# Linked vector chains divided into single steps, all steps laid out anew, and one group of loads moved ahead of another

## What was changed

Linked runs are divided into steps with places of their own: the quantisation of layer 1's inputs and hidden values (13 or 16 steps and a last one), its weight scales (11 steps), the two parts of a layer norm's statistics, of the mean square, of the rotary sum on GpSimd, of normalising by the sums, of the addition and the clip, and the routing (6 steps and 3). Each step waits for the one before it. The two halves' inputs get separate columns in the scratch tile. All places are new, and so are most numbers of filling matmuls. Five loads of layer 2 (0.6 MB) are issued ahead of layer 1's (3.1 MB). `PLACES` is cut to a few rows.

```diff
+BINADES, INPUT_LEVELS, SCALES = 13, 16, 11
@@ transformer_steps
-        us(t + 1.65, "quantise_input3", h)
+        levels3(t + 1.65, h, INPUT_LEVELS)
+        us(t + 1.651, "quantise_input3", h)
...
-        us(t + 19.35, "quantise_hidden3", odd)
+        levels3(t + 19.35, HALVES + odd, INPUT_LEVELS)
+        us(t + 19.351, "quantise_hidden3", odd)
@@ PLACES
-    "query_weights_high": (81,),
-    "weights4_high": (221,),
-    "weights4_low": (225,),
-    "keys_values4": (104, 115),
-    "quantise_input3": (247, 293),
-    "hidden3": (273, 284, 315, 323),
-    "quantise_hidden3": (287, 324),
+    "query_weights_high": (44,),
+    "weights4_high": (47,),
+    "weights4_low": (100,),
+    "keys_values4": (118, 122),
+    "quantise_input3": (296, 380),
+    "hidden3": (307, 326, 392, 418),
+    "quantise_hidden3": (354, 450),
@@ FILL
-    ("context_rows", 0, 0): 1, ("ln_features", 2, 1): 8, ("input3", 1): 15, ("maxima", 4, 0): 19, ("features", 0, 0, 0): 5,
-    ("features", 0, 1, 0): 5, ("features", 2, 1, 1): 11, ("features", 3, 0, 1): 7, ("project", 3, 0, 1, 0): 6,
-    ("project", 3, 1, 2, 1): 5, ("features", 3, 1, 2): 6, ("turn_x3",): 4, ("turn_probs3",): 5, ("turn_xn3",): 10,
+    ("context_rows", 0, 0): 4, ("turn2", 0, 0): 5, ("input3", 1): 11, ("maxima", 4, 0): 9, ("features", 0, 0, 0): 3,
+    ("features", 0, 1, 0): 12, ("features", 2, 1, 1): 13, ("features", 3, 0, 1): 7, ("project", 3, 0, 1, 0): 2,
+    ("project", 3, 0, 2, 1): 5, ("project", 3, 1, 1, 0): 1, ("features", 3, 1, 2): 4, ("route", 3, 2): 2, ("turn_probs3",): 4,
@@ scratch of the quantisation
-        nvt_values = nv_space[:, 0:2 * (HS + TPH * 512)].rearrange("p (i n) -> p i n", i=2)
+        nvt_values = nv_space[:, :].rearrange("p (i n) -> p i n", i=2)
@@ loads, now ahead of those of l1wq, l1wk, l1wv, nvw and l1wo
+            sp.dma_start(l2w[:, :, :], a["l2w"]).then_inc(ld_2, 16)
+            sp.dma_start(l2bqk[:, :], a["l2bqk"]).then_inc(ld_2, 16)
+            sp.dma_start(l2bv[:, :], a["l2bv"].partition_broadcast(SC)).then_inc(ld_2, 16)
+            sp.dma_start(mask4_f[:, :, :], a["mask2"]).then_inc(ld_2, 16)
+            sp.dma_start(mask4T_f[:, :], a["mask2T"]).then_inc(ld_2, 16)
@@ GpSimd
-                    link(pool.tensor_tensor(to_s, to_s, angle, ALU.mult))
-                    pool.tensor_tensor(to_c, to_c, to_s, ALU.add).then_inc(rope_done, 1)
+                    pool.tensor_tensor(to_s, to_s, angles(h, j, 1), ALU.mult).then_inc(rope_scaled, 1)
+                elif part == "rope_sum":
...
+                    pool.wait_ge(rope_scaled, number("rope", *key))
+                    pool.tensor_tensor(to_c, to_c, rotary(rot_s, slot, l, h, j), ALU.add).then_inc(rope_done, 1)
@@ VectorE
-                link(nc.vector.tensor_reduce(am, src, AX.X, ALU.max, apply_absolute_value=True))
-                link(nc.vector.tensor_scalar(am, am, 1.0 / 6.0, gscale[:, g:g + 1], ALU.mult, ALU.mult))
...
+                if k > 0:
+                    dve.wait_ge(piece, number("levels3", tensor, k - 1))
...
+                if k == 0:
+                    ins = nc.vector.tensor_reduce(am, src, AX.X, ALU.max, apply_absolute_value=True)
+                elif k == 1:
+                    ins = nc.vector.tensor_scalar(am, am, 1.0 / 6.0, gscale[:, g:g + 1], ALU.mult, ALU.mult)
...
+                ins.then_inc(piece, 1)
...
-                nc.vector.reciprocal(sum_rec[:, i % 2, :], out_sums[:, :, HD]).then_inc(sums_inv, 1)
-                dve.wait_ge(sums_inv, number("normalise", i))
+                nc.vector.reciprocal(sum_rec[:, i % 2, :], out_sums[:, :, HD]).then_inc(piece, 1)
+
+            def normalise(i):
+
+                out_sums = bank[5 + i % 2][:, 0:HPG * VC].rearrange("p (h d) -> p h d", h=HPG)
+                dve.wait_ge(piece, number("sums", i))
```

More of the change, by code:

```diff
@@ L181, in route @@
         at(slot + 0.87, "top", l, h)
+        for n, part in enumerate(("top_values", "top_gap", "top_places", "top_numbers", "top_hot")):
+            at(slot + 0.871 + 0.001 * n, part, l, h)
         at(slot + 2.44, "top_exp", l, h)
-        at(slot + 3.15, "blend", l, h)
+        for n, part in enumerate(("shares", "shared", "blend")):
+            at(slot + 3.15 + 0.001 * n, part, l, h)
     def output(slot, l, h):
@@ L208, in us, with levels3 @@
         at((t - FIRST_SLOT) / SLOT, part, *key)
+    def levels3(t, tensor, pieces):
+        for k in range(pieces):
+            us(t + 0.00001 * k, "levels3", tensor, k)
     def layer_norm(t, s, h):
         us(t, "ln_stats", s, h)
+        us(t + 0.001, "ln_mean", s, h)
         us(t + 0.11, "ln_rsqrt", s, h)
@@ L321, in transformer_steps @@
     us(25.37, "spread_max3")
-    us(27.55, "scales3")
+    for k in range(SCALES):
+        us(27.55 + 0.00001 * k, "scaling3", k)
+    us(27.551, "scales3")
     for m in range(3):
@@ L494 @@
[L494 to L498, removed]
@@ L520 @@
-    "ones_beside_values": (393,),
-    "low": (404, 407, 410, 436, 441, 452, 463, 487, 519, 513, 523, 534, 584, 593, 596, 654, 657, 676, 735, 746, 762, 768, 792,
[4 rows of a table removed]
-    "values_out": (466, 423, 599, 733, 820, 999, 1174, 1261, 1338, 1473, 1716, 1763, 1890, 1939, 2035, 2036),
-    "rows": (413, 422, 426, 431, 445, 459, 477, 484, 504, 506, 511, 514, 527, 530, 546, 548, 677, 684, 690, 695, 703, 711,
[5 rows of a table removed]
-    "max": (421, 425, 430, 438, 468, 476, 494, 499, 507, 510, 517, 521, 536, 538, 550, 554, 680, 687, 693, 698, 707, 713, 725,
[5 rows of a table removed]
@@ L602 @@
-    "own_low": (1996,),
-    "select": (1990,),
-    "own_add": (2107, 2122, 2138, 2148),
-    "own_wo": (2105, 2113, 2135, 2147),
+    "masks": (3, 386),
+    "context_high": (4, 121),
+    "ln_stats": (0, 1, 85, 120, 132, 170, 252, 336, 374, 459, 479, 593),
+    "ln_mean": (2, 12, 88, 124, 134, 171, 255, 348, 376, 461, 480, 596),
+    "ln_rsqrt": (6, 14, 90, 125, 137, 172, 256, 350, 378, 462, 481, 610),
+    "keys_high": (8, 297),
+    "ln_norm": (7, 16, 97, 126, 142, 174, 261, 353, 381, 464, 483, 641),
@@ new lines @@
+    "x_high": (10, 19, 103, 131, 146, 178, 387, 467),
+    "ln_features": (9, 17, 101, 129, 144, 177, 384, 466),
+    "context_low": (20, 149),
+    "x_low": (11, 21, 107, 133, 147, 182, 390, 468),
+    "constants": (56,),
+    "keys_low": (23, 222),
+    "context_rows": (15, 22, 31, 45, 401, 410, 478, 484),
+    "spread": (5, 27, 28, 210, 238, 241),
+    "context_max": (18, 26, 37, 52, 408, 416, 482, 490),
+    "maxima_out": (32, 59, 420, 494),
+    "place": (24, 29, 33, 218, 245, 247),
+    "maxima": (30, 54, 419, 493),
@@ new lines @@
+    "context_scores": (36, 38, 40, 42, 55, 62, 64, 73, 75, 81, 423, 427, 438, 446, 448, 499, 507, 510, 521, 526),
+    "absolute_sums": (13,),
+    "context_probs": (39, 41, 43, 49, 58, 65, 71, 76, 82, 87, 434, 437, 442, 449, 454, 503, 512, 517, 531, 534),
+    "context_values": (50, 51, 57, 60, 61, 68, 86, 92, 96, 99, 441, 452, 457, 460, 463, 515, 530, 540, 554, 558),
+    "mean": (25,),
+    "mean_scale": (34,),
+    "context_normal": (63, 105, 465, 567),
+    "context_features": (69, 110, 471, 577),
@@ new lines @@
+    "context_turn": (66, 108, 469, 573),
+    "query_weights_high": (44,),
+    "absolute_max3": (48,),
+    "stage_out": (72, 109, 123, 165, 243, 315, 365, 455, 474, 576),
+    "values_of2": (102, 130),
+    "add": (80, 113, 128, 167, 249, 331, 371, 458, 477, 582),
+    "ternary": (35, 46),
+    "values_of2_out": (135, 139),
+    "turn_max3": (67,),
+    "query_weights_low": (53,),
+    "matrix_max3": (70,),
+    "spread_max3": (74,),
+    "ternary_up": (112, 115, 136, 138),
+    "scaling3": (77, 78, 79, 83, 84, 89, 91, 93, 94, 95, 98),
@@ new lines @@
+    "ones_beside_values": (511,),
+    "low": (523, 527, 532, 544, 556, 578, 607, 611, 631, 659, 662, 683, 757, 758, 781, 809, 813, 818, 890, 905, 912, 936, 960,
[4 rows of a table added]
+    "values_out": (583, 529, 772, 857, 980, 1146, 1377, 1480, 1575, 1706, 1972, 2025, 2164, 2254, 2341, 2329),
+    "rows": (539, 547, 549, 562, 570, 584, 591, 595, 622, 626, 648, 650, 672, 674, 682, 686, 825, 833, 839, 844, 853, 861,
[5 rows of a table added]
+    "max": (543, 552, 559, 571, 575, 592, 598, 600, 634, 639, 651, 654, 675, 678, 687, 690, 829, 836, 842, 848, 855, 864, 877,
[5 rows of a table added]
@@ new lines @@
+    "w_high": (629, 652, 668, 671, 691, 712, 729, 777, 1269, 1272, 1280, 1289, 1300, 1317, 1321, 1332, 1847, 1853, 1872, 1875,
+        1886, 1891, 1901, 1912),
+    "wo": (731, 1147, 1234, 1718, 1819, 2210),
+    "add_attn": (739, 1173, 1250, 1751, 1822, 2213),
+    "clip_attn": (741, 1175, 1253, 1758, 1824, 2214),
+    "w_low": (700, 705, 709, 732, 744, 747, 773, 786, 1276, 1282, 1285, 1294, 1305, 1326, 1329, 1338, 1859, 1866, 1876, 1878,
+        1906, 1909, 1919, 1922),
+    "route": (750, 1227, 1291, 1805, 1852, 2223, 2470),
@@ new lines @@
+    "top": (753, 1237, 1293, 1808, 1856, 2225, 2471),
+    "top_values": (754, 1238, 1295, 1810, 1857, 2232, 2472),
+    "top_gap": (764, 1247, 1315, 1812, 1861, 2242, 2474),
```

(174 more changed lines are left out.)

267 lines of the change are left out of this document (115 added, 152 removed), and 178 rows, old and new, of the table PLACES.

## What the kernel has to compute

```python
x = x + L0_xattn(norm(x), ctx, mask)       # 16 heads of 8, 77 context rows
x = x + L0_ffn(norm(x))                    # ternary weights, relu
x = x + L1_xattn(norm(x), ctx)             # 16 heads of 64
x = x + L1_ffn(norm(x))                    # quantised, see below
x = x + L2_xattn(norm(x), ctx, mask)       # masked, own weights
x = x + L2_ffn(norm(x))                    # a transformer of 4 layers
x = x + L3_xattn(norm(x), ctx, mask)
x = x + L3_ffn(norm(x))                    # 8 experts, 2 chosen

def L1_ffn(x):                             # fake quantisation, blocks of 16
    hidden = silu(quant(x) @ quant(gate_w)) * (quant(x) @ quant(up_w))
    return quant(hidden) @ quant(down_w)

def quant(x, global_scale):
    amax = max(abs(x_block))
    sc8 = clip(amax / 6 * global_scale, 0, 448).astype(float8_e4m3fn)
    dq = sc8 / global_scale
    a = clip(abs(x_block) / dq, 0, 6)
    return sign(x_block) * nearest_of_8_levels(a) * dq

for l in range(4):                         # L2_ffn
    x = clip(x + attention(rms(x)), -100, 100)     # causal, 16 heads, 4 kv heads, rotary
    x = clip(x + experts(rms(x)), -100, 100)       # 8 experts of 256, 2 chosen
```

## The kernel as it stood

| | before |
|---|---|
| time, median of 3 runs | 699.85 us |
| time of the profiled execution | 702.24 us |
| its span, slowest core (core 2) | 700.2 us |
| spans of the eight cores | 698.1 to 700.2 us |
| busy: TensorE, VectorE, ScalarE, GpSimd | 620.5, 520.7, 337.7, 276.7 us |
| of TensorE: filling matmuls (line 1268) | 28.8 us |
| DMA engines of the first loads done by | about 28 us |
| first cast of a layer 1 weight (`l1wq_high`) | 44.16 us |

### One profiled run, no edit

How to read it: one execution, slowest core, us unless ns; L and a number is a source line. 1 busy time by engine, 2 the same in 40 slices (tenths; PEclk the granted TensorE clock), 3 DMA queues, 4 the chain that set the end, 5 groups by cost and what they waited for, 6 DMA issues and landing times. The chain is left out here.

```text
span 700.2 us, 16045 instructions; the slowest of 8 cores (698.1 to 700.2 us)
## 1 busy us (share of the span) xinstructions
PE 620.5 (89%) x5871; PEld 527.6 (75%) x5871; DVE 520.7 (74%) x1432; ACT 337.7 (48%) x741; POOL 276.7 (40%) x387
## 2 busy tenths in 40 slices
PE   3998798477888898999999999999999999799888
PEld 2887675246867787788899878889988879466678
DVE  5557696877998798878579998776999735783542
ACT  2233545132565646765436687653467434273321
POOL 6612481221585316656103576730247420451000
PEclk9999999799999999999999999999999999999998
DMA  7400000002061000000051010002301003700310
GB/s 198 135 1 1 0 2 1 0 0 99 1 168 45 27 1 15 15 2 32 2 153 42 15 29 1 3 31 80 104 28 29 1 32 113 249 1 2 119 63 5
DMA packets 13286, 32.31 MB, mean 46 GB/s; under 512 B 2917, under 2 KB 6143, under 8 KB 13082
## 3 DMA queue, kind: packets, MB, share of 16 engines
q1 hardware_dynamic: 13210, 31.28, 14.7%
HBM read 31.21 MB, written 0.07 MB: 45 GB/s over the span
## 5 line engine op out<-in xcount | busy, mean ns | idle before, releaser
L1975 ACT ACTIVATE probs_block<-psum 128x512 f32<-128x512 f32 x136 | 78.5, 599 | 62.6 <-PE psum L1606 52.2
L2498 DVE TENSOR_REDUCE negmax<-psum 128x2 f32<-128x1024 f32 (+3 forms) x104 | 87.1, 847 | 15.7 <-PE psum L1579 6.6
L1239 POOL TENSOR_TENSOR q_shift<-ident,negmax 64x256 fp32r<-64x256 f32 x104 | 66.8, 642 | 75.5 <-issue 42.7
L1226 POOL TENSOR_TENSOR rot_sin<-rot_sin,rope 128x256 f32<-128x256 f32 x80 | 63.1, 788 | 66.2 <-DVE rot_sin L2471 65.0
L1631 PEld LDWEIGHTS psum<-v_ones,probs_block 128*64 128x64 f32 x2176 | 67.4, 138 | 10.3 <-issue 6.5
L1631 PE MATMUL psum<-v_ones,probs_block 128*64 128x65 f32 x2176 | 73.6, 224 | 1.2 <-ACT probs_block L1975 0.7
L1227 POOL TENSOR_TENSOR rot_cos<-rot_cos,rot_sin 128x256 f32<-128x256 f32 (+1 forms) x88 | 65.1, 740 | 6.9
L2486 DVE TENSOR_TENSOR q_parts<-rot_cos,q_parts 64x256 fp32r<-64x256 f32 (+1 forms) x112 | 58.6, 523 | 9.1 <-ACT q_parts L1967 7.0
L1599 PE MATMUL psum<-q_parts,k_high 128*128 128x512 f32 x136 | 60.0, 441 | 2.5 <-ACT probs_block L1975 1.5
L1569 PE MATMUL psum<-k_high,q_parts 128*128 128x512 f32 (+3 forms) x208 | 54.2, 343 | 8.3 <-DVE negmax L2498 5.7
L1606 PE MATMUL psum<-q_shift,k_low 128*128 128x512 f32 x136 | 57.4, 422 | 3.2 <-POOL q_shift L1239 3.2
(11 more groups left out here) (385 smaller groups left out, 1570.9 us busy)
## 6 DMA issues: line engine op xcount, KB each, us to landing
stream<-in_expert_w SPq DMA_DIRECT2D x32, 384.0 KB, 3.6
stream<-in_expert_w SPq DMA_DIRECT2D x8, 768.0 KB, 6.6
aw<-in_attn_w SPq DMA_DIRECT2D x16, 224.0 KB, 2.6
wo_sb<-in_wo SPq DMA_DIRECT2D x4, 512.0 KB, 4.4
rope<-in_rope SPq DMA_DIRECT2D x1, 1024.0 KB, 6.3
nv_space<-in_nvw SPq DMA_DIRECT2D x1, 768.0 KB, 10.8
work<-in_l1wq SPq DMA_DIRECT2D x1, 512.0 KB
work<-in_l1wk SPq DMA_DIRECT2D x1, 512.0 KB
```

The lines of the kernel that those rows point to most:

```text
L1226: link(pool.tensor_tensor(to_s, to_s, angle, ALU.mult))
L1239: ins = pool.tensor_tensor(q_shift[HD:P, g, :, cols], ident[mine, mine].unsqueeze(1).broadcast_to([HD, HPG, HD]), negmax[mine, i % 3, :].u ...
L1975: nc.scalar.activation(probs_block[:, b % PBUFS, :], bank[2 + b % SBUFS], ACT.Exp).then_inc(block_exp, 1)
L2498: nc.vector.tensor_reduce(negmax[:, i % 3, 2 * pair:2 * pair + 2], scores, AX.X, ALU.max, negate=True).then_inc(max_done, 1)
```

## Expected

TensorE was taken to bound the kernel from about 150 us, busy 422 of 453 us; 3 us quantising stretch, 1 its clock, 3 transformer layers and 1 layer 2's weights made 8 us, 699.9 to 692 us, range 682 to 702.

## On the chip

The edit cost 0.71% of the run time.

The kernel after takes 705.93 us (median of 20 runs) beside 699.97 us for the kernel before: ratio 1.0071, 95% interval 1.0058 to 1.0083. It is slower by 5 to 6 us, where the forecast was 8 us faster.

A forecast was written before the change was run, and what follows sets the result against it.

The forecast's parts named there:

- The fewer filling matmuls (82 for 107) follow from smaller gaps and are not counted again: Whole kernel: TensorE's filling matmuls go from 107 to 82 because gaps shrink; no separate time was counted for it.
- a delay of some 2 us costs nothing: Start: 0.6 MB put ahead of layer 1's 3.1 MB, which landed near 28 us and is first read at 44 us.
- 5 us from the early layers: Ahead of the transformer layers: 3 us from the quantising stretch, 1 us from its low clock, 1 us from layer 2's weights.
- 3 from the quantising stretch: Layer 1, 105 to 147 us: short urgent steps get in between the divided quantising chain's steps, 3 us.
- 1 from its clock: Quantising stretch, 105 to 147 us, where TensorE's clock was at 0.84: 1 us expected from that low clock.
- 1 from weights prepared early: Layer 2's weights prepared earlier, in TensorE's gaps: 1 us.
- The layer norm that had stood behind the quantising chain until 131.32 us: Layer 1, VectorE: the other half's norm, statistics ended at 124.27 us, waited behind the linked chain; dividing lets steps in between.
- TensorE's 6.2 us wait: Layer 1: TensorE waits 6.2 us for the quantising chain's result, which ends at 131.41 us on VectorE.
- 3 us from the transformer layers: Transformer layers: a tenth of TensorE's 31 us idle time saved by divided norms, clips and routing, 3 us.
- The way to the other side that the prediction named: In-order engines stand before a late-input step: 6 us more idle, nothing gained ahead, 706 us; slower had chance 0.18.

## Looking back

### Why the prediction was wrong

The kernel had been forecast at 692 us, 8 us faster, and came out at 705.9 us beside 700.0 us, 5 to 6 us slower. The main cause is TensorE's clock in the last transformer layer and the last layer: with the filling matmuls in these two layers as before, and all else of the change kept, the kernel took 700.2 us instead of 705.9 us, and TensorE's clock from 600 to 684 us on the slowest core was 0.96 instead of 0.86. Filling matmuls are matmuls whose result nobody reads, run to span a wait of TensorE.

1. **Failed: "The fewer filling matmuls (82 for 107) follow from smaller gaps and are not counted again".** This step took fillers for dead work in a gap and put the effect of their removal on the clock at nothing. Its premise failed too: at the end of the kernel the gaps had not shrunk. Where ten fillers had spanned 2.5 us ahead of the last norm's transpose, TensorE now idled 2.48 us. The clock stood at its lower level, 1.2 GHz for 2.4, for longer: 0.86 granted over 84 us, 11.8 us not granted, for 0.97 and 2.5 us before. From the first norm of the last transformer layer to the end, the eight cores took 127.8 us in the mean. The old order took 124.9 us in an execution whose clock stood at 0.81 for its last 22 to 42 us, and 121.5 us at an undisturbed clock (with its steps divided, which left the time as it was), so some 6 us were lost there; with the fillers of the last two layers back it was 123.1 us. The kernel before with only the thin table of fillers took 708.4 us beside its 699.8 us. The Trainium skill, "TensorE: Matmul & The Clock Gate", section "HAM oscillation — how this bites in real kernels", tells of waits in which the gate falls back and the work behind them starts at half rate; the traces agree (0.97 with the waits filled, 0.82 to 0.86 with them open). The waits here were shorter than those of the page: on the slowest core none was over 1.65 us ahead of a fall of the clock behind 600 us, and the one of 2.48 us came when it had fallen already. The clock fell behind several short waits in a row.

2. **Failed: "a delay of some 2 us costs nothing".** The 0.6 MB of loads put ahead of layer 1's were priced by the first cast of one layer 1 weight, at 44 us. The quantised weights and their scales are loaded in the same group and were read much earlier, at 20.6 to 22.7 us in the old kernel already, where the scales had landed at 18.6 to 21.1 us. In the new kernel the scales landed 3.8 us later in the mean, VectorE came up at 21.0 us on the slowest core, and it stood for 2.0 to 4.6 us on the eight cores, with everything behind it in its order. With only these loads back in their place the kernel took 703.5 us instead of 705.9 us, and the second half's features ahead of layer 2's cross attention were ready 2.6 us earlier.

3. **Roughly held, for another reason: 5 us from the early layers** (3 from the quantising stretch, 1 from its clock, 1 from weights prepared early). At the second half's features ahead of layer 2's cross attention the new order was 4.0 us ahead in the mean, and 6.6 us with the loads as before. That the total came near was luck as far as the traces tell. The layer norm that had stood behind the quantising chain until 131.32 us ran at 131.21 us on the slowest core, TensorE's 6.2 us wait became 6.4 us, and the clock in that stretch was 0.79 for 0.84 on the slowest core. The gain that the slowest core's trace shows lies 18 us later, where a maximum of the next attention got ahead of what was one linked chain: from TensorE's rows to the turned maxima 2.5 us for 5.0 us. What the weights prepared early brought, no run isolates.

4. **Failed: 3 us from the transformer layers.** From the second half's features ahead of layer 2's cross attention to the last transformer layer the time was 409.9 us for 408.6 us, and no kernel with the new order was below 409.2 us. TensorE was busy 424 of 453 us there, for 422 us before. The three cores whose clock stood at 0.92 to 1.00 from 160 to 182 us took 408.6 to 409.1 us, as before; the five with 0.84 or less took 409.9 to 411.8 us. So the loss goes with the clock, and the new order gained nothing that shows. With the division alone, in the old order, the kernel took 699.1 us beside 699.8 us.

5. **Not foreseen: the slowest of eight.** The forecast reckoned for one core. The slowest core lost more than the mean. Over all executions of each kernel, the mean of the eight spans went from 696.2 to 698.6 us and the mean span of the slowest core from 698.0 to 703.2 us, and the cores of one execution lay 6.6 to 12.4 us apart, where they had lain 1.8 to 5.7 us apart. With the late fillers back, the mean was 694.2 us, 2 us ahead of the old kernel, and the time was only that of before. The new order's cores differ by 5 us already ahead of layer 2's cross attention, the old order's by 2 us. The three whose clock stayed at 1.00 up to 60 us were there at 159.8 to 161.1 us, the five with 0.97 at 162.0 to 164.7 us. Why some dip there and others do not, no run isolates.

The way to the other side that the prediction named, an engine standing before a late step, was real (point 2), but was the smaller part of it, and it struck ahead of the transformer layers, not in them. The new order with both the late fillers and the loads as before wasn't tried; if 5.7 us and 2.5 us add up it would come to some 698 us (an estimate).

### What to carry to other kernels

Work that computes nothing may be holding the clock. Before it is thinned, ask of each place whether the wait that it spans has gone, and check the granted clock of the stretch behind it, on every core. When a group of loads is put back in the queue, price the delay against the earliest reader of any of them, in the new order. Look through the profile that is to be the yardstick for disturbances of its own: here the end of the kernel before looked 3 us too slow. And in a kernel timed by its slowest core, compare the spread of the cores before and after: a gain that some cores have and others lack is not yet a gain.

### What the runs showed of the hardware

One program on eight cores doing the same work spread by 10.7 us in one execution, at mean clocks of 0.954 to 0.971, and by 2.5 us (694.8 to 697.3 us) in one of the old order and fillers with the steps divided. Which core is last changes from run to run: core 7 with 704.4 us in the profiled execution after, core 5 with 704.6 us in the next. The Trainium skill, "TensorE: Matmul & The Clock Gate", section "What's actually happening", says that the same kernel can count different numbers of slow matmuls, as the observation of TensorE's activity runs free of the program; the cores here, alike in program and unlike in clock, agree with it.

The granted clock also took a third value, 0.81, in the profiled execution before. Eighteen microseconds of the last layer's experts, with TensorE busy for 17.4 us of them, held 129 matmuls at 0.81 and 154 at 1.00. The 0.81 began at 657 us on cores 4 to 7 and at 677 us on cores 0 to 3. From the start of the last transformer layer to the end, cores 4 to 7 took 125.7 to 125.8 us and cores 0 to 3 took 123.8 to 124.1 us. So 20 us more at 0.81, 3.9 us of clock not granted, went with 1.8 us more time: a lower clock did not cost its full share. Much of that stretch is the waits around the last layer's attention, which may not lengthen with it; no run here isolates that.
